# Attention with a mixture of experts on one core: GpSimd forms the query-key products of two window places an iteration ahead

## The chip, the core and the metric

The kernel runs on one core of a Trainium2 chip. The metric is the device time of one execution in microseconds (us); lower is better. The engines are named as the profile names them: PE is TensorE (PEld its weight loads), DVE is VectorE, ACT is ScalarE, POOL is GpSimd, SP is SyncE, which here only issues transfers.

## The reference

The input is 16 sequences of 512 tokens of 128 features. After a layer norm, two branches are added to the input: windowed attention (16 heads of 8 features, each token looks at itself and 3 neighbours on either side, so a window of 7 places) and a mixture of 8 experts of rank 64 with the best 2 taken per token. In short:

```
xn = layernorm(x)
q, k, v = xn @ w_q + b_q, xn @ w_k + b_k, xn @ w_v + b_v      # 16 heads x 8
scores[s, head, place] = sum over 8 features of q[s] * k[s - 3 + place]   # place 0..6
attn = softmax(scores / sqrt(8), over the places inside the sequence)
out  = sum over places of attn * v[s - 3 + place];  y_attn = out @ w_o + b_o
h = gelu(xn @ W1[e]);  y_moe = sum over the best 2 experts e of gate_e * 2 * (h @ W2[e])
result = x + y_attn + y_moe
```

All is float32.

## The kernel before

Each of the 128 partitions holds 64 consecutive tokens. They are worked in 8 groups of 8 tokens (`GROUPS`), a group in two halves of 4 tokens (`HALF`), so one half of one group is a tile of 128 partitions by 512 (`HD`, 4 tokens x 128 features). The order of the instructions on each engine is written out by hand, engine by engine, as a loop `body(t)` for t = 1 to 7 after a written-out start; semaphores join the engines. In iteration t the kernel finishes the attention of group t, forms the expert hidden values of group t+1, projects group t+2 and normalises group t+3, so five groups are in flight.

`KV` is one SBUF tensor that holds, per partition, the queries (place 8n+j for token j of group n), then the values and keys. The queries of late groups lie over values that are no longer used. `prod[0]` and `prod[1]` (128 x 7 x 512, one per half) first hold the query-key products and then the products of probabilities and values.

The steps that matter, in the order of one iteration:

- ACT `q_in(t, h)` copies the query of half h into the PSUM bank `qbank[h]`.
- DVE `products(t, h)` (L857) multiplies the query with the keys of all 7 places into `prod[h]`: 128 x 3584 elements. For h = 0 it waits until PE has summed the half before out of `prod[0]`, for h = 1 until `attention_out(t-1, 1)` has read `prod[1]` (`s_oT`). Between the two stands `low_part(t+2)` (L805), which waits for ACT to copy the transposed input of group t+2.
- The 8 products of a head must be summed into a score. For half 1 DVE does it all in `scores(t)` (L864, 448 scores). For half 0 the 448 scores are shared: PE does 3 chunks of 128 scores, DVE the last 64 in `scores_left(t)` (L871). PE needs two steps: `scores_T(t)` (L1114) sums by 8 accumulating transposes per chunk, ACT copies the sums to `scT` (L617), and PE `scores(t)` (L1122) transposes each chunk back into `qbank[0]`.
- The softmax on DVE (L894 to L966) follows, with ACT's exponentials, then `weighted(t, 0)` (L915), `choose(t+2)` (the two best experts), and `weighted(t, 1)`.
- PE `attention_out(t, h)` (L1174) sums the 7 places out of `prod[h]` by 28 transposes; `project_out` (L1194) applies `w_o`.

PE runs, per iteration: `attention_out(t-1,1)`, `project_out(t-1,0)`, `scores_T(t)`, `project_out(t-1,1)`, `scores(t)`, `gates_T(t+1)` (L1170), `project(t+2)` (L1070), `experts_out(t,0)` and `(t,1)` (L1133), six of the eight `hidden(t+1)` chunks (L1157), `attention_out(t,0)`, the other two `hidden` chunks, `transposes(t+3)` (L1055). For t = 6 and 7 there is no `project`, for t from 5 on no `transposes`, for t = 7 no `hidden` either; the last attention sums are cut in parts, after 30 transposes that only keep PE busy (L1288).

POOL runs, per iteration: `gated(t,0)` (L459: four multiplications of the hidden values with gates that a DMA has spread over the partitions), `weigh(t+1)` (L433, L448: the gates of group t+1, which `gates_T(t+1)` on PE waits for), `gated(t,1)`, two `result` additions (L424), and, for t up to 3, `scale_group(t+4)` (L377 to L407: the layer norm's scale). SP waits for the `result` additions before it stores a group and then sends the next group's gates to DRAM and back (L336, L345); `gated(t+1,0)` waits for that.

## Time and profile before

| | |
|---|---|
| median of 3 runs | 274.39 us (274.38 to 275.56) |
| the profiled execution's own time | 276.83 us |
| its span in the trace | 273.8 us |
| granted TensorE clock, mean | 0.998 |
| PE busy | 255.9 us (93%) |
| DVE busy | 257.4 us (94%) |
| ACT busy | 167.7 us (61%) |
| POOL busy | 144.7 us (53%) |

The span is what the trace covers, from the first instruction to the last; the profiled execution's own time has 3.0 us around it. PE's busy time counts overlapping matmuls once; a group's mean of one matmul (275 ns) is longer than the distance from one to the next (112 ns), because they are pipelined.

### The profile page before, as it was taken

To read this page: it belongs to the slowest core of one execution; us is meant where nothing else is said; L and a number is where in the kernel's file an instruction comes from. 1 tells how busy PE (TensorE), PEld (TensorE's weight loads), DVE (VectorE), ACT (ScalarE), POOL (GpSimd) and SP (SyncE) were. 2 spreads that over 40 slices of the span, in tenths; PEclk is the share of its full clock that TensorE was granted. 3 is DMA by queue.
4 is the path that set the end of the run, shared out by engine and by line. 5 is a ranking of instruction groups with operands and counts; after the bars stand their busy time and mean duration, and the time that the engine had idled before them with its cause. 6 is when DMAs were issued, how large, how long until landed. Compare 5 with 4: busy or idle time off the path is not lost.

```text
span 273.8 us, 5169 instructions
## 1 busy us (share of the span) xinstructions
PE 255.9 (93%) x1856; PEld 235.7 (86%) x1856; DVE 257.4 (94%) x510; ACT 167.7 (61%) x444; POOL 144.7 (53%) x174
## 2 busy tenths in 40 slices
PE   2989887898999999999999999999999999799985
PEld 2577776787999889988999899988998999699975
DVE  4969999999999999999999999998999999999993
ACT  1299987685469676768469656957563743544111
POOL 2633309902797379557954868036921695079100
PEclk9999999999999999999999999999999999999999
DMA  7755393001912670287026700491039302670102
GB/s 220 210 154 154 118 210 63 2 0 62 221 33 84 159 150 0 83 166 142 0 85 155 153 0 19 128 226 20 1 111 204 76 4 81 155 155 2 77 0 77
DMA packets 13399, 27.12 MB, mean 99 GB/s; under 512 B 1079, under 2 KB 2750, under 8 KB 13374
## 3 DMA queue, kind: packets, MB, share of 16 engines
q1 hardware_dynamic: 12940, 26.15, 38.0%
q10 hardware_dynamic: 434, 0.65, 0.7%
q8 instruction: 14, 0.23, 0.4%
q14 instruction: 11, 0.09, 0.1%
HBM read 22.34 MB, written 4.46 MB: 98 GB/s over the span
## 4 chain that ended last, share of the span: by engine, by line
PE 70%; DVE 17%; ACT 9%; DMA 1%; issue 1%; ACTq 0%; DVEq 0%
PE chain L1174 17%; PE ybank L1133 14%; PE front L1157 9%; PE front L1070 7%; PE chain L1114 5%; DVE qbank L864 4%; PE ybank L1194 3%; PE chain L1157 3%; DVE prod L857 3%; DVE prod L915 3%; PE chain L1070 3%; PE front L1055 2%; ACT hid L578 2%; DMA const_sb<-in_const_dram 1%; DVE qbank L900 1%; DVE smax L894 1%
## 5 line engine op out<-in xcount | busy, mean ns | idle before, releaser
L459 POOL TENSOR_TENSOR hid<-hid,spread_gates 128x512 f32<-128x512 f32 x64 | 80.1, 1285 | 46.4 <-DMA spread_gates<-gates_dram 35.0
L857 DVE TENSOR_TENSOR prod<-qbank,KV 128x3584 f32<-128x3584 f32 x16 | 62.2, 3886 | 1.0 <-PE chain L1174 0.9
L915 DVE TENSOR_TENSOR prod<-qbank,KV 128x3584 f32<-128x3584 f32 (+2 forms) x19 | 62.1, 3292 | 0.0
L1133 PEld LDWEIGHTS ybank<-w_sb,hid 128*128 128x128 f32 x512 | 59.7, 192 | 0.7
L1133 PE MATMUL ybank<-w_sb,hid 128*128 128x128 f32 x512 | 59.7, 275 | 0.0
L1174 PE MATMUL chain<-const_sb,prod 128*128 128x128 f32 x413 | 47.8, 273 | 2.3 <-DVE prod L915 1.6
L1174 PEld LDWEIGHTS chain<-const_sb,prod 128*128 128x128 f32 x413 | 45.7, 141 | 4.3 <-issue 1.8
L578 ACT ACTIVATE hid<-front 128x512 f32<-128x512 f32 x48 | 27.3, 593 | 7.6 <-PE front L1157 5.4
L864 DVE TENSOR_REDUCE qbank<-prod 128x448 f32<-128x3584 f32 x8 | 31.1, 3894 | 0.2
L1114 PE MATMUL chain<-const_sb,prod 128*128 128x128 f32 x192 | 22.8, 275 | 0.0
L601 ACT ACTIVATE qbank<-qbank 128x448 f32<-128x448 f32 x16 | 8.4, 528 | 23.0 <-DVE qbank L900 22.6
L414 POOL TENSOR_TENSOR group_rstd<-group_rstd,const_sb 128x8 f32<-128x8 f32 (+1 forms) x6 | 8.6, 1432 | 26.0 <-DVE group_rstd L745 26.0
L1114 PEld LDWEIGHTS chain<-const_sb,prod 128*128 128x128 f32 x192 | 22.2, 193 | 0.1
L1157 PE MATMUL front<-x_hi,w_lo 128*128 128x512 f32 x48 | 20.7, 432 | 1.6 <-ACT logit L568 1.0
L1070 PE MATMUL front<-wp_lo,x_hi 128*128 128x392 f32 x48 | 17.1, 357 | 2.6 <-DVE x_lo L805 1.7
L562 ACT ACTIVATE KV<-front 128x256 f32<-128x256 f32 x48 | 18.7, 390 | 1.4 <-PE front L1070 1.4
L517 ACT ACTIVATE xn<-X,group_shift,group_rstd 128x127 f32<-128x127 f32 x48 | 19.1, 513 | 0.0
L1157 PE MATMUL front<-x_lo,w_hi 128*128 128x512 f32 x48 | 19.0, 395 | 0.0
L1157 PE MATMUL front<-x_hi,w_hi 128*128 128x512 f32 x48 | 18.9, 394 | 0.0
L607 ACT ACTIVATE oT_sb<-chain 128x512 f32<-128x512 f32 x14 | 8.4, 598 | 15.7 <-PE chain L1174 15.7
L424 POOL TENSOR_TENSOR X<-X,oT_sb 128x512 f32<-128x512 f32 x14 | 17.7, 1286 | 0.0
L1070 PE MATMUL front<-wp_hi,x_lo 128*128 128x392 f32 x48 | 16.4, 342 | 0.0
(154 smaller groups left out, 505.6 us busy)
## 6 DMA issues: line engine op xcount, KB each, us to landing
spread_gates<-gates_dram SPq DMA_DIRECT2D x32, 512.0 KB, 8.8
X<-in_x_dram SPq DMA_DIRECT2D x7, 512.0 KB, 3.6
out_dram<-X SPq DMA_DIRECT2D x7, 512.0 KB, 2.8
X<-in_x_dram SPq DMA_DIRECT2D x2, 256.0 KB, 4.4
out_dram<-X SPq DMA_DIRECT2D x2, 256.0 KB, 2.0
prod<-in_x_dram SPq DMA_DIRECT2D x2, 168.0 KB, 4.9
prod<-in_w_dram ACTq DMA_DIRECT2D x1, 256.0 KB, 5.7
w_sb<-in_w_dram SPq DMA_DIRECT2D x1, 256.0 KB, 3.8
```

The costliest lines, as they stand in the source:

```text
L459: nc.gpsimd.tensor_tensor(hid[:, i, :], hid[:, i, :], spread_gates[:, m, h * HD:(h + 1) * HD], ALU.mult).then_inc(s_hidg, 1)
L517: last = act.activation(xn[:, j, 0:FREE], X[:, bass.ds(n * GROUP + j, 1), 0:FREE], ACT.Identity, bias=shift[:, j:j + 1], scale=rstd[:, j:j ...
L562: act.activation(spread(v, [(K0 - V0) * DIM, 2], [1, DIM]), rounds[j % 3][:, 0:2 * DIM].rearrange("p (c n) -> p c n", c=2), ACT.Copy)
L578: act.activation(hid[:, i, :], rounds[i % 3][:], ACT.Gelu).then_inc(s_hid, 1)
L857: nc.vector.tensor_tensor(prod[h][:], spread(qbank[h][:, 0:1], [0, WINDOW], [1, HD]), windows(K0, slot), ALU.mult).then_inc(s_qk, 1)
L864: nc.vector.tensor_reduce(qbank[1][:, 0:HALF * WH], spread(prod[1][:, 0, 0:1], [HEAD_DIM, HALF * WH], [1, HEAD_DIM]), AX, ALU.add).then_in ...
L915: return nc.vector.tensor_tensor(spread(prod[h][:, 0, first * DIM:first * DIM + 1], [HD, WINDOW], [HEAD_DIM, pairs], [1, HEAD_DIM]), sprea ...
L1070: last = nc.tensor.matmul(bank[:, 0:width], a, b[:, 0:width], start=i == 0, stop=i == 2)
L1114: last = nc.tensor.matmul(chain[0][:, c * P:(c + 1) * P], p, ident, is_transpose=True, start=d == 0, stop=d == HEAD_DIM - 1)
L1133: last = nc.tensor.matmul(ybank[h][:, j * DIM:(j + 1) * DIM], hid[:, h * CHUNKS + m, j * P:(j + 1) * P], w2_sb[:, m, :], start=False, stop ...
L1157: last = nc.tensor.matmul(rounds[i % 3][:], a[:, m * P:(m + 1) * P], c[:, h * HALF:(h + 1) * HALF, :], start=a is w1_lo, stop=a is w1_hi a ...
L1174: last = nc.tensor.matmul(bank[:, j * P:(j + 1) * P], prod[h][:, k, j * DIM:(j + 1) * DIM], ident, is_transpose=True, start=k == 0, stop=k ...
```

## The change

From group 2 on (`AHEAD_FROM`), places 0 and 1 of the window (`AHEAD`) are multiplied by POOL instead of DVE, for both halves, one iteration before they are needed: `products_ahead(t+1)` stands in POOL's `body(t)` behind the two `result` additions and ahead of `scale_group(t+4)`. It reads the query from `KV` (SBUF), not from `qbank`, and writes to `ahead[0]` and `ahead[1]`, which lie over the queries of groups 0 and 1 in `KV`. DVE's `products` then cover 5 places (128 x 2560). DVE's `scores` of half 1 becomes two reductions: 320 scores out of `prod[1]` and 128 out of `ahead[1]`. For half 0 PE now does 2 chunks for t from 2 on instead of 3: the first out of `ahead[0]`, the second (places 2 and 3) out of `prod[0]`; DVE's `scores_left` takes 192 scores instead of 64. Iterations 0 and 1 stay as they are.

```diff
-TURNED = 3
-TAIL = HALF * WH - TURNED * P
+TURNED = (3, 3, 2, 2, 2, 2, 2, 2)
+AHEAD = 2
+AHEAD_FROM = 2
+        ahead = [KV[:, AHEAD * HALF * h:AHEAD * HALF * (h + 1), :].rearrange("p (k j) n -> p k (j n)", k=AHEAD)
+                 for h in range(2)]
...
+            def products_ahead(n):
+
+                pool.wait_ge(s_qkv_sb, projected(n, GROUP - 1))
+                for h in range(2):
+                    if n == AHEAD_FROM:
+                        pool.wait_ge(s_q, 4)
+                    elif h == 0:
+                        pool.wait_ge(s_scT, n)
+                    else:
+                        pool.wait_ge(s_score[1], n)
+                    slot = n * GROUP + h * HALF
+                    nc.gpsimd.tensor_tensor(ahead[h][:], spread(KV[:, slot, 0:1], [0, AHEAD], [1, HD]),
+                                            spread(windows(K0, slot), [DIM, AHEAD], [1, HD]),
+                                            ALU.mult).then_inc(s_ahead, 1)
...
                 for h in range(2):
                     result(t - 1, h)
+                if AHEAD_FROM <= t + 1 < GROUPS:
+                    products_ahead(t + 1)
                 if active(t + 4):
                     scale_group(t + 4)
...
                         act.wait_ge(s_pv, 2 * n - 4)
                         act.wait_ge(s_qk, 2 * n - 4)
+                        if by_pool(n - 3):
+                            act.wait_ge(s_ahead, aheads(n - 3, 1))
...
+                n = TURNED[t] * P
+                act.activation(scT[:, 0:n], chain[0][:, 0:n], ACT.Copy).then_inc(s_scT_sb, 1)
...
+                k = by_pool(t)
                 nc.vector.tensor_tensor(
-                    prod[h][:], spread(qbank[h][:, 0:1], [0, WINDOW], [1, HD]), windows(K0, slot),
-                    ALU.mult).then_inc(s_qk, 1)
+                    prod[h][:, k:WINDOW, :], spread(qbank[h][:, 0:1], [0, WINDOW - k], [1, HD]),
+                    spread(windows(K0, slot + k), [DIM, WINDOW - k], [1, HD]), ALU.mult).then_inc(s_qk, 1)
...
+                n = by_pool(t) * HW
+                last = nc.vector.tensor_reduce(qbank[1][:, n:HALF * WH],
+                                               spread(prod[1][:, by_pool(t), 0:1],
+                                                      [HEAD_DIM, HALF * WH - n], [1, HEAD_DIM]), AX, ALU.add)
+                if n:
+                    dve.wait_ge(s_ahead, aheads(t, 1))
+                    last = nc.vector.tensor_reduce(qbank[1][:, 0:n],
+                                                   spread(ahead[1][:, 0, 0:1], [HEAD_DIM, n], [1, HEAD_DIM]),
+                                                   AX, ALU.add)
+                last.then_inc(s_score[1], 1)
...
-                pe.wait_ge(s_qk, 2 * t + 1)
...
-                for c in range(TURNED):
+                early = by_pool(t) * HW // P
+                if early:
+                    pe.wait_ge(s_ahead, aheads(t, 0))
+                for c in range(TURNED[t]):
+                    if c == early:
+                        pe.wait_ge(s_qk, 2 * t + 1)
+                    src = ahead[0] if c < early else prod[0]
```

On PE, from the end of `attention_out(t-1, 1)` to `gates_T(t+1)` in a middle iteration, the program before has these rows (`chain0`, `qbank0`, `ybank0` are PSUM banks of half 0):

```order
L1194 MATMUL ybank0<-w_out,oT_sb0 128x128 x3
L1114 MATMUL chain0<-const_sb,prod0 128x128 [waits s_oT_sb,s_qk]
L1114 MATMUL chain0<-const_sb,prod0 128x128 x23
L1194 MATMUL ybank1<-w_out,oT_sb1 128x128 [waits s_oT_sb]
L1194 MATMUL ybank1<-w_out,oT_sb1 128x128 x3
L1122 MATMUL qbank0<-const_sb,scT 128x128 [waits s_scT_sb]
L1122 MATMUL qbank0<-const_sb,scT 128x128 x2
L1170 MATMUL chain0<-const_sb,gates 128x128 [waits s_scT_sb,s_gate]
```

The changed program has, at the same place on PE:

```order
L1242 MATMUL ybank0<-w_out,oT_sb0 128x128 x3
L1160 MATMUL chain0<-const_sb,KV 128x128 [waits s_ahead,s_oT_sb]
L1160 MATMUL chain0<-const_sb,KV 128x128 x7
L1160 MATMUL chain0<-const_sb,prod0 128x128 [waits s_qk]
L1160 MATMUL chain0<-const_sb,prod0 128x128 x7
L1242 MATMUL ybank1<-w_out,oT_sb1 128x128 [waits s_oT_sb]
L1242 MATMUL ybank1<-w_out,oT_sb1 128x128 x3
L1170 MATMUL qbank0<-const_sb,scT 128x128 [waits s_scT_sb]
L1170 MATMUL qbank0<-const_sb,scT 128x128
L1218 MATMUL chain0<-const_sb,gates 128x128 [waits s_scT_sb,s_gate]
```

8 of the 24 summing transposes and 1 of the 3 transposes back are gone, the first 8 no longer wait for DVE's products, and the wait for the gates (`s_gate`) stands right behind them as before.

On POOL, behind the last `gated` of an iteration, the changed program has these rows, where `KV<-KV` is `products_ahead`:

```order
L472 TENSOR_TENSOR hid<-hid,spread_gates 128x512 [waits s_hid] x3
L437 TENSOR_TENSOR X<-X,oT_sb 128x512 [waits s_y_sb] x2
L486 TENSOR_TENSOR KV<-KV 128x1024 [waits s_scT,s_qkv_sb]
L486 TENSOR_TENSOR KV<-KV 128x1024 [waits s_score1]
L390 TENSOR_TENSOR group_mean<-group_st 128x8 [waits s_xn,s_stat]
```

Before, `group_mean`, the first step of `scale_group`, followed the two additions directly.

## Rows read from the trace of the kernel before

**Rows 1.** The page: busy time, share of the span and instructions per engine.

```profile
PE 255.9 (93%) x1856; PEld 235.7 (86%) x1856; DVE 257.4 (94%) x510; ACT 167.7 (61%) x444; POOL 144.7 (53%) x174
```

**Rows 2.** The chain of waits, pieces in order of time: start us, us, what.

```profile
101.68 2.69 PE chain L1114 x24
...
131.87 2.67 PE chain L1114 x24
...
161.81 2.69 PE chain L1114 x24
...
195.36 0.33 PE qbank L1122 x3
...
219.48 3.90 DVE prod L857
...
237.58 3.25 PE chain L1174 x28
...
245.38 3.90 DVE prod L857
```

**Rows 3.** Single lines: instructions, ns least/median/greatest, first and last start us, shapes.

```profile
L857 DVE TENSOR_TENSOR prod<-qbank,KV x16: 3880/3884/3894, 24.7 to 245.4; 128x3584 f32<-128x3584 f32 x16
...
L864 DVE TENSOR_REDUCE qbank<-prod x8: 3881/3895/3897, 43.5 to 249.3; 128x448 f32<-128x3584 f32 x8
...
L871 DVE TENSOR_REDUCE qbank<-prod x8: 678/683/689, 47.3 to 253.1; 128x64 f32<-128x512 f32 x8
...
L459 POOL TENSOR_TENSOR hid<-hid,spread_gates x64: 1256/1286/1308, 42.3 to 250.4; 128x512 f32<-128x512 f32 x64
```

**Rows 4.** Groups by shape, POOL: busy us, mean ns, idle before.

```profile
L433 POOL TENSOR_TENSOR g_sel<-g_sel,g_first 128x64 f32<-128x64 f32 x8 | 2.4, 295 | 0.6
```

**Rows 5.** Timeline of POOL in iterations 1 to 3: start us, us, what, [idle before].

```profile
83.45 2.52 POOL L424 TENSOR_TENSOR X<-X,oT_sb 128x512 f32<-128x512 f32 x2
87.50 0.21 POOL L377 TENSOR_TENSOR group_mean<-group_st 128x8 f32<-128x8 f32 x1 [1.53 <-ACT xn L517]
...
91.40 0.20 POOL L407 TENSOR_TENSOR group_shift<-group_mean,group_rstd 128x8 f32<-128x8 f32 x1
97.22 5.01 POOL L459 TENSOR_TENSOR hid<-hid,spread_gates 128x512 f32<-128x512 f32 x4 [5.62 <-DMA spread_gates<-gates_dram]
...
105.22 0.33 POOL L448 TENSOR_TENSOR gates<-g_sel 128x64 f32<-128x64 f32 x1
...
124.76 5.02 POOL L459 TENSOR_TENSOR hid<-hid,spread_gates 128x512 f32<-128x512 f32 x4 [3.35 <-DMA spread_gates<-gates_dram]
...
132.76 0.33 POOL L448 TENSOR_TENSOR gates<-g_sel 128x64 f32<-128x64 f32 x1
```

**Rows 6.** Timeline of PE's weight loads: `gates_T(3)` and `gates_T(4)`.

```profile
105.59 0.14 PEld L1170 LDWEIGHTS chain<-const_sb,gates 128*128 128x128 f32 x1 [0.24 <-POOL gates L448]
...
135.49 0.14 PEld L1170 LDWEIGHTS chain<-const_sb,gates 128*128 128x128 f32 x1
```

**Rows 7.** Timeline of iteration 4: `weigh(5)` on POOL and `gates_T(5)` on PE.

```profile
159.18 0.20 POOL L433 TENSOR_TENSOR g_first<-g_exp,const_sb 128x8 f32<-128x8 f32 x1 [1.78 <-ACT g_exp L613]
...
162.20 0.33 POOL L448 TENSOR_TENSOR gates<-g_sel 128x64 f32<-128x64 f32 x1
...
165.45 0.14 PEld L1170 LDWEIGHTS chain<-const_sb,gates 128*128 128x128 f32 x1
```

**Rows 8.** Timeline of DVE in iterations 5 and 6.

```profile
189.59 1.29 DVE L805 TENSOR_TENSOR x_lo<-front,x_hi 128x512 fp32r<-128x512 f32 x2 [0.64 <-ACT x_hi L534]
...
211.10 3.88 DVE L915 TENSOR_TENSOR prod<-qbank,KV 128x3584 f32<-128x3584 f32 x1
215.03 3.89 DVE L857 TENSOR_TENSOR prod<-qbank,KV 128x3584 f32<-128x3584 f32 x1
219.48 3.89 DVE L857 TENSOR_TENSOR prod<-qbank,KV 128x3584 f32<-128x3584 f32 x1 [0.56 <-PE chain L1174]
```

**Rows 9.** Timeline of PE: `attention_out(5, 1)`.

```profile
216.22 3.22 PE L1174 MATMUL chain<-const_sb,prod 128*128 128x128 f32 x28
```

More of the change, by code:

```diff
@@ L138, in attention_and_experts @@
         ssum = [sb(f"ssum{h}", [P, HW]) for h in range(2)]
[L139 removed]
+        scT = sb("scT", [P, max(TURNED) * P])
         oT_sb = [sb(f"oT_sb{h}", [P, HD]) for h in range(2)]
@@ L257, in attention_and_experts @@
         s_qk = sem("s_qk")
+        s_ahead = sem("s_ahead")
         s_scT = sem("s_scT")
@@ L289, in windows, with by_pool, aheads @@
             return bass.AP(a.tensor, a.offset, [list(a.ap[0]), [DIM, WINDOW], [1, HD]])
+        def by_pool(t):
+            return AHEAD if t >= AHEAD_FROM else 0
+        def aheads(t, h):
+            return 2 * (t - AHEAD_FROM) + h + 1
         def spread(a, *dims):
@@ L616, in scores_in @@
                 act.wait_ge(s_scT, t + 1)
-                act.activation(scT[:], chain[0][:, 0:TURNED * P], ACT.Copy).then_inc(s_scT_sb, 1)
+                n = TURNED[t] * P
+                act.activation(scT[:, 0:n], chain[0][:, 0:n], ACT.Copy).then_inc(s_scT_sb, 1)
             def halo_end_in():
@@ L856, in products @@
                 dve.wait_ge(s_q, 2 * t + h + 1)
+                k = by_pool(t)
                 nc.vector.tensor_tensor(
-                    prod[h][:], spread(qbank[h][:, 0:1], [0, WINDOW], [1, HD]), windows(K0, slot),
-                    ALU.mult).then_inc(s_qk, 1)
+                    prod[h][:, k:WINDOW, :], spread(qbank[h][:, 0:1], [0, WINDOW - k], [1, HD]),
+                    spread(windows(K0, slot + k), [DIM, WINDOW - k], [1, HD]), ALU.mult).then_inc(s_qk, 1)
             def scores(t):
                 dve.wait_ge(s_qk, 2 * t + 2)
-                nc.vector.tensor_reduce(qbank[1][:, 0:HALF * WH],
-                                        spread(prod[1][:, 0, 0:1], [HEAD_DIM, HALF * WH], [1, HEAD_DIM]),
-                                        AX, ALU.add).then_inc(s_score[1], 1)
+                n = by_pool(t) * HW
[8 more added lines that the diff above has]
+                last.then_inc(s_score[1], 1)
             def scores_left(t):
                 dve.wait_ge(s_score[0], t + 1)
-                nc.vector.tensor_reduce(qbank[0][:, TURNED * P:HALF * WH],
-                                        spread(prod[0][:, TURNED * P * HEAD_DIM // HD, TURNED * P * HEAD_DIM % HD:],
-                                               [HEAD_DIM, TAIL], [1, HEAD_DIM]),
+                n = TURNED[t] * P
+                nc.vector.tensor_reduce(qbank[0][:, n:HALF * WH],
+                                        spread(prod[0][:, n * HEAD_DIM // HD, n * HEAD_DIM % HD:],
+                                               [HEAD_DIM, HALF * WH - n], [1, HEAD_DIM]),
                                         AX, ALU.add).then_inc(s_score_left, 1)
@@ L1109, in scores_T @@
                     pe.wait_ge(s_gT_sb, 1)
-                for c in range(TURNED):
+                early = by_pool(t) * HW // P
[5 more added lines that the diff above has]
+                    src = ahead[0] if c < early else prod[0]
+                    first = src[:, c * P // HW:c * P // HW + 1, 0:1]
                     for d in range(HEAD_DIM):
-                        p = bass.AP(prod[0][:].tensor, c * P * HEAD_DIM + d,
-                                    [list(prod[0][:].ap[0]), [HEAD_DIM, P]])
+                        p = bass.AP(first.tensor, first.offset + d, [list(first.ap[0]), [HEAD_DIM, P]])
                         last = nc.tensor.matmul(chain[0][:, c * P:(c + 1) * P], p, ident,
@@ L1120, in scores @@
                 pe.wait_ge(s_scT_sb, t + 1)
-                for c in range(TURNED):
+                if TURNED[t] * P <= by_pool(t) * HW:
+                    pe.wait_ge(s_qk, 2 * t + 1)
+                for c in range(TURNED[t]):
                     last = nc.tensor.transpose(qbank[0][:, c * P:(c + 1) * P], scT[:, c * P:(c + 1) * P], ident)
```

1 line of the change is left out of this document (removed).

## The prediction, made before the changed kernel ran

> **What bounds the kernel now.** I read the page first. PE and DVE are both busy for over nine tenths of the span, POOL for half of it [rows 1]. So a share of busy time cannot say which of the two sets the end; the chain of waits can. In it the summing transposes of `scores_T` come at 101.68, 131.87 and 161.81 us, and nearly everything between them is PE's [rows 2]: from iteration 2 to 5 PE sets the pace, one iteration in 29.9 to 30.2 us. From 219.48 us on the chain changes: `products(6,1)` starts there when PE has freed `prod[1]`, DVE then leads to PE's `attention_out(6,0)` at 237.58, PE leads back to `products(7,1)` at 245.38, and DVE leads from there to the last sums [rows 2]. So the saving has to be read in two parts: on PE up to `attention_out(5,1)`, on DVE behind it.
>
> **What the change takes off PE.** `scores_T` took 2.69 us for 24 transposes, 0.112 each; 8 fewer save 0.90. The transposes back took 0.33 for 3; one fewer saves 0.11 [rows 2]. Together 1.01 us an iteration, with 0.9 and 1.1 as bounds, for t = 2 to 7.
>
> **What it takes off DVE, and gives back.** The reduction of 3584 elements took 3.895 us and that of 512 took 0.683, so 1.045 ns an element [rows 3]. The product of 3584 took 3.884 [rows 3]; 1024 fewer save 1.07 per half. `scores_left` grows by 1024 elements: +1.07. The split of `scores` adds one instruction: 683 ns less 512 x 1.045 leaves 0.15 us of fixed cost as the upper bound; the lower is nothing, if the second reduction starts up while the first one drains. I take the middle, 0.08. Net per iteration: -1.07 - 1.07 + 1.07 + 0.08 = -0.99.
>
> **What it adds to POOL.** No row shows a POOL multiplication of 1024 columns. 512 take 1.286 us [rows 3], 64 take 0.295 [rows 4]: 2.21 ns a column, so 2.42 us; twice the 512 is 2.57. I take 2.4, 4.8 us a pair, six pairs. Where do they lie? In iteration 1 the two `result` additions end at 85.97; `scale_group(5)` takes from 87.50 to 91.60, 4.1 us; `gated(2,0)` starts at 97.22, when its gates have landed, having idled 5.62 [rows 5]. The store and the gates' DMA on SP wait for the additions, which stay ahead of the new products, so 97.22 does not move. The products and `scale_group(5)` fill 8.9 of 11.25 us. That cover would be gone at 3.57 us a product. Behind the new instructions on POOL stands only `scale_group`, whose output ACT's `normalise` needs an iteration later. The wait for `s_ahead` on PE and DVE is then met some 10 us early (91 against 101.5 us), and the one in ACT's projection copies concerns products made three iterations earlier: both cost nothing.
>
> **Where PE's saving is taken away: iteration 2.** Behind `scores(2)` PE runs `gates_T(3)`. Its weight load started at 105.59 after 0.24 us of idling for POOL's gates [rows 6], which POOL began writing at 105.22 and ended at 105.55 [rows 5]. POOL got there from 97.22 by `gated(2,0)` and `weigh(3)` without a gap, and none of that moves. So PE comes to `gates_T(3)` 1.01 us earlier and stands 1.25 us there; iteration 2 gives PE nothing. One iteration later the gates end at 133.09 and PE loads at 135.49 [rows 5, 6]: 2.4 us to spare. In iteration 4 they end at 162.53 and PE loads at 165.45 [rows 7]. So iterations 3, 4 and 5 give their 1.01 each: 3.03 us up to `attention_out(5,1)`.
>
> **Whether DVE keeps up.** `attention_out(5,1)` must find `weighted(5,1)` done. DVE ended it at 211.10 + 3.88 = 214.98 [rows 8]; PE began at 216.22 [rows 9]. In iteration 5 DVE already waited 0.64 us for ACT's `x_hi` [rows 8], which hangs on PE's transposes; so the shorter `products(5,0)` only lengthens that wait, and from there DVE gains 1.07 (half 1), loses 1.07 (`scores_left`) and 0.08. Measured from iteration 5's start, PE comes 1.01 earlier and DVE 0.08 later: of 1.24 us of margin 0.15 is left, about the 0.14 that a signal takes (weighted(6,0) ended at 237.44, PE began at 237.58 in [rows 2]). It just fits. In iterations 3 and 4 the margins were larger.
>
> **Behind it, DVE's part.** `products(6,1)` waits for PE (0.56 us before, [rows 8]), so it comes 3.03 earlier; `products(6,0)` being shorter is worth nothing. From there to `attention_out(6,0)`: -1.07 + 1.07 + 0.08 = +0.08. From 237.58 to 245.38 the chain is PE's 7.8 us, unchanged; `products(7,0)` is covered. From `products(7,1)` to the end +0.08 again. What PE saves in iterations 6 and 7 becomes waiting.
>
> **Sum.** -3.03 + 0.16 = -2.87, so -2.9 us. The profiled execution took 276.83 us of its own (span 273.8), so 273.9 by the same measure, span 270.9. The median of the runs shown is 274.39, lower than the profiled one; the difference carries over: **271.5 us**, 1.1% less. A change within 0.5% (1.4 us) of the median is about what a measurement cannot tell from none.
>
> **A rule weighed.** The rows first: `scores`, the longest DVE instruction, stays between 3.881 and 3.897 us in all its 8 runs, and POOL's multiplications between 1.256 and 1.308, though each meets the other in some iterations and not in others [rows 3]. So the sum charges DVE nothing for 29 us more of POOL. The Trainium skill (GPSIMD Engine Reference, Specifications) says that the two share their SBUF interfaces, with contention for DVE instructions in a 2-port mode or with two SBUF inputs. DVE's products take the query from PSUM, so the rule would charge nothing either; by it the sum would suffer if they read both operands from SBUF.
>
> **The rivals.**
>
> *Iteration 2 gives something after all.* If the gates' DMA lands earlier, or PE makes up the time (DVE does get through iteration 2 sooner), one more 1.01: 270.5 us. Against it: the idle before `gates_T(3)` is in the rows. If all six iterations counted, 6.06: 268.3 us; the change of the chain at 219.48 speaks against that.
>
> *DVE becomes the bound in iterations 3 to 5.* Then an iteration saves only what DVE leaves: the margin at `attention_out(5,1)` is nearly nothing. With half of PE's saving lost in each, 1.5 less 0.16: 274.39 - 1.4 = 273.0 us. For it: the small margin, and that DVE waits at two places for PE's products, so that shifts do not add. Against it: only iteration 5 is that close.
>
> *No change.* The waits hold each other: `x_hi`, `s_oT` and the gates each take an iteration's saving. 274.3 us. Only the gates' wait is in the rows.
>
> *Slower: POOL's product costs twice what I take.* The place is ahead of `gated(2,0)`. At 5.14 us a product, two take 10.3 and `scale_group` 4.1, against 11.25: `gated(2,0)` and the gates of group 3 come 3.1 us late, and PE with them. A turn of POOL from `gated` to `gated`, 27.54 before (97.22 to 124.76, [rows 5]), becomes 97.22 to 112.99 (the additions' end, 15.8) plus 14.4 = 30.2; after two such turns the gates of group 5 are 3.1 + 2 x 2.7 = 8.5 late, of which 4.7 are to spare (2.9 of PE, and 1.8 that `weigh(5)` waited for ACT, [rows 7]). PE is 3.8 late, iteration 5 gives 1.0 back, DVE's splits take 0.16: 274.39 + 3.8 - 1.0 + 0.16 = 277.3 us. It turns from gain to loss at about 4.65 us a product (2.2 late, then 1.7 a turn, 5.6 less 4.7 is 0.9, which iteration 5 takes back). For it: both operands and the output lie in one tensor and one operand is repeated, a form no row shows. Against it: POOL's multiplications of 512 vary by 4% only.
>
> **How the numbers follow.** The forecast 0.56, with a range of its own of 271.0 to 272.1 (the bounds 0.9 and 1.1 on three iterations, 0 to 0.15 on two splits, and 0.2 for the margin in iteration 5). One more iteration 0.12; all six 0.05; DVE the bound 0.16; no change 0.05; slower 0.06. The range 270.1 to 273.3 holds the forecast, most of the second case and most of the fourth. Faster by over 0.5% (under 273.0): 0.56 + 0.12 + 0.05 + half of 0.16 = 0.81. Within 0.5%: 0.08 + 0.05 = 0.13. Slower: 0.06.
>
> **What the changed profile would show.** POOL's new line at 2.4 us, twelve times, with `gated(2,0)` still near 97.2. PE idle for over a microsecond ahead of `gates_T(3)`, at 105.6 as before. Then `scores_T` at distances of 28.9 to 29.0 us from iteration 3 on, a longer wait of DVE ahead of `products(6,1)` and `products(7,1)` (0.56 us before the first becomes about 1.5), and the distance from `products(6,1)` to `attention_out(6,0)` unchanged. The forecast is wrong if `products(t,1)` or `attention_out(t,1)` waits for DVE in iterations 3 to 5, if `gated(2,0)` is late, or if DVE's instructions become longer beside POOL's.

## The result, and the profile after

The changed kernel takes 273.52 us (median of 20 executions, 271.77 to 274.96). The kernel before took 275.25 us in the 20 executions beside it (274.11 to 277.26). The ratio, with its 95% interval, is 0.993 [0.9906, 0.9954]: 0.7% or 1.9 us less (the two medians differ by 1.7). The forecast was 2.9 us less, and 271.5 us; the time lies outside the range of 270.1 to 273.3. Of the 2.0 us between 271.5 and 273.52, 0.86 is that the kernel before itself came out at 275.25 here and not at the 274.39 from which I reckoned. The other 1.2 is the effect, which is smaller than forecast: 1.7 us by the medians, 1.9 by the ratio.

Two rows of the page after, for [rows 1]: busy time of each engine, and POOL's new line as a group.

```profile
PE 248.4 (92%) x1802; PEld 228.4 (84%) x1802; DVE 251.8 (93%) x516; ACT 166.8 (62%) x444; POOL 172.5 (64%) x186
...
L486 POOL TENSOR_TENSOR KV<-KV 128x1024 f32<-128x1024 f32 x12 | 28.2, 2380 | 0.0
```

PE lost 7.5 us of busy time and DVE 5.6, but the end moved by less. The chain of waits after (start us, us, what) stands for [rows 2]:

```profile
104.42 0.33 POOL gates L461
104.80 0.33 PE chain L1218
...
160.36 1.78 PE chain L1160 x16
...
189.31 1.78 PE chain L1160 x16
...
216.02 2.84 DVE prod L891
218.88 2.83 DVE qbank L899
221.71 1.13 DVE qbank L904
222.83 1.67 DVE qbank L913
...
234.19 3.25 PE chain L1222 x28
...
241.98 2.84 DVE prod L891
...
267.37 0.69 DVE X L983
```

`scores_T` takes 1.78 us instead of 2.69, as forecast. The two late products start at 216.02 and 241.98 instead of 219.48 and 245.38, and the distance from `products(6,1)` to `attention_out(6,0)` is 18.17 us instead of 18.10, as forecast. New is that the chain passes through POOL's gates and `gates_T(3)` (L1218). The profiled execution took 272.28 us of its own (span 270.5), against 276.83 (273.8) before. That difference, 4.55 us, is more than the medians show, so one trace of each kernel doesn't explain the result. Of the 4.55, 1.25 lies outside the spans (3.0 us around the one before, 1.8 around the one after), and 1.2 is there already when `attention_out(1,1)` starts, ahead of PE's first changed instruction.

The next table therefore holds every kernel that ran, cut at the starts of `attention_out(t-1, 1)` on PE: when it comes in iteration 2, how long iterations 2 to 5 take, and what is left from `attention_out(5,1)` to DVE's last addition. All are from one trace each; the last columns are the median time, its ratio to the kernel before, and in how many executions the mean granted clock of TensorE was below 0.9955 (for the kernel before, of the 59 executions beside the experiments).

| kernel | start | it. 2 | it. 3 | it. 4 | it. 5 | rest | median us | ratio | clock lower |
|---|---|---|---|---|---|---|---|---|---|
| before, shown | 97.57 | 30.18 | 29.95 | 29.96 | 28.56 | 54.48 | | 1 | 10 of 59 |
| before, e5 | 96.36 | 29.95 | 29.95 | 29.94 | 28.54 | 54.49 | 274.42 | 0.998 | 2 of 12 |
| changed | 96.35 | 30.62 | 29.28 | 28.95 | 27.56 | 54.61 | 273.52 | 0.993 | 13 of 20 |
| changed, e1 | 96.62 | 30.73 | 29.27 | 28.93 | 27.53 | 55.96 | 273.39 | 0.993 | 6 of 7 |
| e2 | 96.34 | 30.32 | 29.94 | 29.95 | 28.55 | 52.47 | 272.42 | 0.990 | 1 of 7 |
| e3 | 96.65 | 30.18 | 29.28 | 28.92 | 27.53 | 52.49 | 269.84 | 0.981 | 1 of 6 |
| e4 | 96.16 | 29.29 | 29.29 | 28.92 | 27.53 | 55.90 | 272.46 | 0.990 | 6 of 6 |
| e6 | 96.83 | 30.16 | 29.27 | 28.92 | 27.54 | 56.29 | 273.08 | 0.992 | 4 of 6 |
| e7 | 96.65 | 30.11 | 29.96 | 29.97 | 28.56 | 54.48 | 274.69 | 0.999 | 4 of 12 |
| e8 | 96.37 | 28.93 | 28.91 | 28.94 | 27.53 | 52.51 | 268.14 | 0.976 | 0 of 5 |
| e9 | 96.52 | 30.56 | 29.27 | 28.94 | 27.54 | 54.60 | 272.21 | 0.989 | 1 of 6 |
| e10 | 97.18 | 30.72 | 30.88 | 30.49 | 28.65 | 59.83 | 281.31 | 1.020 | 6 of 6 |
| e11 | 96.40 | 29.96 | 29.29 | 28.92 | 27.56 | 54.58 | 273.4 | 0.994 | 9 of 12 |
| e12 | 96.67 | 29.95 | 29.95 | 29.94 | 28.54 | 54.46 | 274.4 | 0.998 | 4 of 12 |

Against the second trace of before, which starts at the same place, the changed kernel's trace gains 1.86 us: +0.67 in iteration 2, -0.67, -0.99 and -0.98 in iterations 3 to 5, +0.12 behind. Two of these terms aren't the forecast's. Iteration 2 is the first. It differs from trace to trace: in the five whose instructions are the same up to its end (changed, e1, e3, e6, e9) it takes 30.16 to 30.73 us, 30.45 in the mean. In it PE waits for the gates (timeline of PE: start us, us, what, [idle before]):

```profile
102.96 0.38 PE L1170 MATMUL qbank<-const_sb,scT 128*128 128x128 f32 x2
104.80 0.33 PE L1218 MATMUL chain<-const_sb,gates 128*128 128x128 f32 x1 [1.46 <-POOL gates L461]
```

Iteration 3 is the second. ACT in it, from the first exponentials to the Gelu of the hidden values, and then PE (their timelines):

```profile
140.18 0.53 ACT L633 ACTIVATE qbank<-qbank 128x448 f32<-128x448 f32 x1 [2.74 <-DVE qbank L942]
...
143.02 3.20 ACT L547 ACTIVATE xn<-X,group_shift,group_rstd 128x127 f32<-128x127 f32 x8
146.23 1.28 ACT L610 ACT_TABLE_LOAD   x1
147.53 1.08 ACT L610 ACTIVATE hid<-front 128x512 f32<-128x512 f32 x2
...
148.18 0.50 PE L1205 MATMUL front<-x_hi,w_lo 128*128 128x512 f32 x1
```

PE issues the `hidden(4)` matmuls 0.23 us apart, the one before at 147.73; the next comes at 148.18, not at 147.96, when ACT has emptied the first bank. ACT came there without a gap from the second exponentials, and those had waited for DVE. Why DVE is later here than one iteration on is in its timeline, first of iteration 3, then of iteration 4:

```profile
138.60 0.28 DVE L761 BATCH_NORM_STATS2 group_st<-X 128x6 f32<-128x128 f32 x1
138.81 0.61 DVE L936 TENSOR_REDUCE smax<-qbank 128x64 f32<-128x448 f32 x1
139.33 0.28 DVE L761 BATCH_NORM_STATS2 group_st<-X 128x6 f32<-128x128 f32 x1
...
140.97 0.61 DVE L942 TENSOR_TENSOR qbank<-qbank,smax 128x448 f32<-128x448 f32 x1
```

```profile
168.01 0.62 DVE L936 TENSOR_REDUCE smax<-qbank 128x64 f32<-128x448 f32 x1
...
169.86 0.63 DVE L942 TENSOR_TENSOR qbank<-qbank,smax 128x448 f32<-128x448 f32 x1
```

In iteration 3 the statistics of group 7 (L761) stand between the steps of the softmax, and the second L942 starts 14.00 us after `attention_out(2,1)` (126.97); in iteration 4, which has no group left to take statistics of, 13.61 us after `attention_out(3,1)` (156.25). The Gelu follows 0.38 us later too (20.56 against 20.18 us). So in iteration 3 the chain DVE, ACT, PE ends last and not PE's own work. That it does is tested below (e4, e8); that the statistics are what delays it is read from these timelines alone, as no run moves them.

### The profile page after: what moved, and what is told of

It reads as the page before. It is cut to its first block, busy times and chain, and to the rows that moved or that the text cites. A ratio compares the mean times of both kernels' runs of the same rounds, so it can differ in the third digit from the quotient of the medians.

```text
span 270.5 us, 5088 instructions
## 1 busy us (share of the span) xinstructions
PE 248.4 (92%) x1802; PEld 228.4 (84%) x1802; DVE 251.8 (93%) x516; ACT 166.8 (62%) x444; POOL 172.5 (64%) x186
## 4 chain that ended last, share of the span: by engine, by line
PE 45%; DVE 22%; DMA 11%; ACT 11%; POOL 5%; issue 3%; SPq 2%; POOLq 0%; ACTq 0%; DVEq 0%
PE chain L1222 12%; PE ybank L1181 9%; DMA spread_gates<-gates_dram 7%; PE front L1205 7%; PE front L1112 4%; DVE qbank L899 4%; POOL hid L472 3%; DVE prod L891 3%; DVE prod L957 3%; PE chain L1205 2%; ACT xn L547 2%; DVE qbank L913 2%; DMA prod<-in_x_dram 2%; DVE qbank L942 2%; PE chain L1112 2%
## 5 line engine op out<-in xcount | busy, mean ns | idle before, releaser
L891 DVE TENSOR_TENSOR prod<-qbank,KV 128x2560 f32<-128x2560 f32 (+1 forms) x16 | 49.4, 3086 | 2.3 <-PE chain L1222 2.1
L1222 PE MATMUL chain<-const_sb,prod 128*128 128x128 f32 x413 | 47.8, 273 | 2.8 <-DVE prod L957 2.1
L1222 PEld LDWEIGHTS chain<-const_sb,prod 128*128 128x128 f32 x413 | 45.6, 141 | 4.9 <-issue 2.6
L486 POOL TENSOR_TENSOR KV<-KV 128x1024 f32<-128x1024 f32 x12 | 28.2, 2380 | 0.0
L899 DVE TENSOR_REDUCE qbank<-prod 128x320 f32<-128x2560 f32 (+1 forms) x8 | 24.7, 3093 | 0.2
L627 ACT ACTIVATE qbank<-KV 128x512 f32<-128x512 f32 x16 | 9.5, 598 | 12.9 <-DVE g_sel L869 9.6
```

Of the source, the lines that this page charges most:

```text
L486: nc.gpsimd.tensor_tensor(ahead[h][:], spread(KV[:, slot, 0:1], [0, AHEAD], [1, HD]), spread(windows(K0, slot), [DIM, AHEAD], [1, HD]), AL ...
L891: nc.vector.tensor_tensor(prod[h][:, k:WINDOW, :], spread(qbank[h][:, 0:1], [0, WINDOW - k], [1, HD]), spread(windows(K0, slot + k), [DIM, ...
L899: last = nc.vector.tensor_reduce(qbank[1][:, n:HALF * WH], spread(prod[1][:, by_pool(t), 0:1], [HEAD_DIM, HALF * WH - n], [1, HEAD_DIM]), ...
L1222: last = nc.tensor.matmul(bank[:, j * P:(j + 1) * P], prod[h][:, k, j * DIM:(j + 1) * DIM], ident, is_transpose=True, start=k == 0, stop=k ...
```

## The experiments

Three accounts were to be told apart. First, that the loss sits where the trace shows it (the gates in iteration 2, ACT in iteration 3). Second, that something general costs time: POOL's 28 us of products beside DVE's. Third, that executions differ from the traced one, by a later start or by TensorE's clock. From e2 on, an edit is against the changed kernel, if nothing else is said.

**e1, the changed kernel again**, no edit.

> The changed kernel itself, as the yardstick for the others on the same chip. Theory A (PE saves 1.0 us in iterations 4 and 5 and 0.65 in iteration 3; iteration 2 gives nothing because gates_T(3) waits for POOL; iterations 6 and 7 give nothing because DVE sets the pace there): 1.9 to 2.2 us under the kernel before, ratio 0.993. The step of the first prediction (three full iterations): 2.9 us, ratio 0.9895.

Measured: 273.39 us (272.6 to 274.88, 7 executions), 0.9929 [0.9895, 0.9964]. The iterations repeat within 0.11 us, but the rest takes 1.35 us more. At the last sums the earlier trace of the changed kernel has (timeline of PE):

```profile
258.80 1.75 PE L1222 MATMUL front<-const_sb,prod 128*128 128x128 f32 x14 [2.26 <-DVE prod L957]
260.73 1.75 PE L1222 MATMUL chain<-const_sb,prod 128*128 128x128 f32 x14 [0.19 <-DVE prod L957]
```

and e1 has:

```profile
259.16 2.08 PE L1222 MATMUL front<-const_sb,prod 128*128 128x128 f32 x14 [2.25 <-DVE prod L957]
261.09 3.06 PE L1222 MATMUL chain<-const_sb,prod 128*128 128x128 f32 x14
```

The same 14 transposes take 3.06 us instead of 1.75. The busy time by stretch of e1 (columns: stretch and its length, busy time of PE, PEld, DVE, ACT, POOL, granted clock, DMA share, GB/s) shows why:

```profile
234.00:240.00 6.00, 5.47 (x43) 5.17 (x44) 6.00 (x3) 4.07 (x8) 2.02 (x2) 1.00 1.05 228
256.00:262.00 6.00, 3.75 (x28) 3.26 (x26) 5.97 (x6) 0.38 (x1) 0.00 (x0) 0.87 0.00 0
262.00:268.00 6.00, 6.00 (x48) 6.00 (x48) 3.65 (x4) 1.04 (x3) 0.00 (x0) 0.85 0.00 0
```

The granted clock fell to its lower level (1.2 instead of 2.4 GHz) for part of the last two stretches, behind a wait of 2.25 us. In the trace above the same wait left it at 1.00. So the fall comes in some executions and not in others.

A fall also comes at another place, early in the kernel. Every trace has a wait of PE of about 1.7 us for DVE's `x_lo`, which ends near 42 us. Behind it the clock fell in e1, e3, e7 and e12, and in none of the other ten traces. PE in e3 behind that wait, and the stretch from 42 to 44 us in e3 and then in the first trace of the changed kernel:

```profile
41.83 0.62 PE L1112 MATMUL front<-wp_lo,x_hi 128*128 128x392 f32 x1 [1.66 <-DVE x_lo L838]
```

```profile
42.00:44.00 2.00, 2.00 (x7) 2.00 (x8) 2.00 (x2) 0.99 (x5) 2.00 (x3) 0.50 0.84 165
```

```profile
42.00:44.00 2.00, 2.00 (x12) 1.97 (x12) 2.00 (x2) 1.71 (x10) 2.00 (x3) 1.00 0.54 111
```

It costs little: those four start `attention_out(1,1)` at 96.62 to 96.67 us, seven of the other ten at 96.16 to 96.52. And it means that a low mean clock doesn't say where the fall was. One fall gives a mean of 0.992 to 0.994, at the last sums in e4's trace and at 41.8 us in e7's and e12's; two give 0.987 or 0.988, as in e1's trace, which has both.

Over the 27 executions of the changed kernel, the 8 with a mean clock of 1.0 took 272.7 us on average, the 13 with 0.994 took 273.5, the 6 with 0.987 or 0.988 took 274.3. These means hold falls at any place.

**e2, PE's three chunks kept**, with DVE's and POOL's part of the change.

```diff
-TURNED = (3, 3, 2, 2, 2, 2, 2, 2)
+TURNED = (3,) * GROUPS
```

> POOL still forms the two places, but PE sums three chunks in every iteration as before, so DVE's scores_left is back at 64 scores. Theory A: PE sets the pace up to attention_out(5,1), so iterations 2 to 5 gain nothing; in iterations 6 and 7 DVE sets it and loses 1.07 us in each with 0.08 given back: 2.0 us under the kernel before, the same as the change as made, by wholly other iterations. Rival B (DVE sets the pace throughout): about 2 us in each of six iterations, 10 us or more under the kernel before. Rival C (the gain of the change is PE's alone): no gain.

Measured: 272.42 us, 0.9902 [0.9868, 0.9936], no less gain than the whole change. Iterations 3 to 5 take their time of before; the trace's gain comes all from the rest, which is 2.02 us shorter than in e5's trace of before; DVE sets the pace there and `scores_left` stays short. Iteration 2 is 0.37 longer, so the trace explains 1.7 of the 2.7 us that the ratio gives; the other 1.0 is of the size by which e5's trace is short for its kernel (see how the terms add up). PE's saving and DVE's saving are worth something in different stages.

**e3, three chunks in the last two iterations only.**

```diff
-TURNED = (3, 3, 2, 2, 2, 2, 2, 2)
+TURNED = (3, 3, 2, 2, 2, 2, 3, 3)
```

> As the change, but PE sums three chunks again in iterations 6 and 7, where PE waits for DVE. Theory A: the 1.07 us that scores_left takes back from DVE in each of these two iterations is gone: 2.1 us under the changed kernel, 4.1 under the kernel before; products(7,1) starts 1.07 earlier against products(6,1). Rival (PE is the bound there too): 1.0 us an iteration slower than the changed kernel.

Measured: 269.84 us, 0.9807 [0.9772, 0.9842], 3.5 us under e1. The rest takes 52.49 instead of 54.61 us, so 2.12. The remainder fits the falls behind the two late waits being gone, which no run separates; the mean clock was lower in 1 of 6 executions, the traced one, and its fall is the early one at 41.8 us. The waits at the two late places are short (timeline of PE):

```profile
232.94 1.83 PE L1222 MATMUL chain<-const_sb,prod 128*128 128x128 f32 x15 [0.42 <-DVE prod L957]
...
256.49 1.75 PE L1222 MATMUL front<-const_sb,prod 128*128 128x128 f32 x14 [0.17 <-DVE prod L957]
```

**e4, the gates behind the projection.** PE's `gates_T(t+1)` runs after `project(t+2)`, and ACT's copy of the gates after five of the eight projection copies.

```diff
-                if active(u):
-                    gates_T(u)
                 if active(v):
                     project(v, odd)
+                if active(u):
+                    gates_T(u)
...
```

> As the change, but gates_T(t+1) stands behind project(t+2) on PE, and gates_in behind the five projection copies on ACT, so PE no longer stands waiting for POOL's gates in iteration 2 (1.5 us in the trace of the changed kernel). Theory A: 0.7 to 1.5 us under the changed kernel, the distance from attention_out(1,1) to attention_out(2,1) falls from 30.6 to about 29.4 as in iteration 3, no longer to 28.95 since ACT's chain sets it. Rival (the gates' wait covers nothing, another wait ends just as late): no difference.

Measured: 272.46 us, 0.99 [0.9867, 0.9934]. In the trace iteration 2 falls from 30.62 to 29.29 us, iteration 3 stays at 29.29. So the wait for the gates was all that held iteration 2 above iteration 3, and something else holds both 0.35 above iteration 4. The median keeps 0.9 against e1, of 1.33 by this trace or 1.16 by the mean of the five traces (30.45 to 29.29). The clock doesn't tell the two kernels apart: its mean was lower in all six executions here, in the traced one at the last sums (timeline of PE), and in six of seven in e1.

```profile
257.25 2.16 PE L1224 MATMUL front<-const_sb,prod 128*128 128x128 f32 x14 [2.25 <-DVE prod L959]
259.20 3.01 PE L1224 MATMUL chain<-const_sb,prod 128*128 128x128 f32 x14
```

**e5, the kernel before again.**

> The kernel before itself, for a second trace of it. In the one trace of it so far attention_out(1,1) starts at 97.57 us, in the traces of the changed kernel and its variants at 96.2 to 96.7, though nothing ahead of that point was changed. Theory A (this is the input transfers' own scatter, and that one trace was a late one): here it starts nearer to 96.5, the tail from there is as before, the ratio is 1.00. Rival (the changed program starts earlier by 1.2 us for a reason of its own, and that is the larger part of its gain): 97.5 again. In the tail, PE's idle time ahead of the first last sum is 1.2 us and its clock stays at full.

Measured: 274.42 us (274.0 to 276.14, 12 executions), 0.9982 [0.996, 1.0003]. `attention_out(1,1)` starts at 96.36 and not at 97.57, so the change isn't needed for those 1.2 us between the first two traces. They are there already when PE's early wait for `x_lo` ends, at 43.02 us in the first trace of before, 41.82 in e5 and 41.78 in the changed kernel's, long before POOL's first product (84.54). The gates come earlier too. POOL, start us, us, what:

```profile
95.22 5.01 POOL L459 TENSOR_TENSOR hid<-hid,spread_gates 128x512 f32<-128x512 f32 x4 [4.82 <-DMA spread_gates<-gates_dram]
...
103.22 0.33 POOL L448 TENSOR_TENSOR gates<-g_sel 128x64 f32<-128x64 f32 x1
```

The gates end 7.19 us after `attention_out(1,1)` starts; in [rows 5] it was 7.98, in the changed kernel 8.40. The same turn of POOL after (timeline of POOL):

```profile
82.08 2.50 POOL L437 TENSOR_TENSOR X<-X,oT_sb 128x512 f32<-128x512 f32 x2
84.54 4.74 POOL L486 TENSOR_TENSOR KV<-KV 128x1024 f32<-128x1024 f32 x2
...
93.16 0.20 POOL L420 TENSOR_TENSOR group_shift<-group_mean,group_rstd 128x8 f32<-128x8 f32 x1
96.45 5.00 POOL L472 TENSOR_TENSOR hid<-hid,spread_gates 128x512 f32<-128x512 f32 x4 [3.08 <-DMA spread_gates<-gates_dram]
```

POOL still idles 3.08 us for the DMA, so its own products don't hold `gated(2,0)`; the gates land later. From their transfer's issue to `gated(2,0)` it is 8.25 and 8.28 us in the two traces of before, and 8.20 to 8.97 in nine with POOL's products. The landing itself varies without these products as well: the median of the group's four transfers, from issue to landing, is 8.4, 8.7, 8.7, 9.0 and 9.0 us in the five traces in which POOL forms none by then (before, e5, e10, e11, e12), and 8.3 to 9.1 in the nine others. So a late landing needs no products; a small effect of theirs isn't excluded.

**e6, a longer bridge ahead of the last sums**: 45 transposes that only keep PE busy instead of 30.

```diff
-TAIL_WARM = 30
+TAIL_WARM = 45
```

> As the change, but 45 instead of 30 transposes keep PE busy ahead of the last sums. In one trace of the changed kernel PE waited 2.26 us there and went on at full clock; in the repeat it waited 2.25 us and the clock fell, and the last sums took 1.3 us longer. Theory D (the longer wait that the change leaves at the end lets the clock fall in a part of the executions): the wait is 0.6 us, no execution shows a granted clock of 0.987, the median is 0.5 to 1 us under the changed kernel's (ratio to before about 0.990). Rival (the clock falls for another reason): as the changed kernel, 0.993, with the same spread of clocks.

Measured: 273.08 us (271.53 to 273.93), 0.9916 [0.9885, 0.9946]. The last sums kept their clock, but in the traced execution it fell at the other wait, ahead of `attention_out(6,0)` (timeline of PE):

```profile
234.17 4.92 PE L1222 MATMUL chain<-const_sb,prod 128*128 128x128 f32 x28 [1.95 <-DVE prod L957]
```

28 transposes take 4.92 us instead of 3.25. The wait there was 1.41 us in e5's trace of before, and no fall is seen in it. The mean clock was lower in 4 of 6 executions. This experiment missed: one bridge doesn't tell, since there are two late waits.

**e9, both waits bridged**: e6, and 14 idle transposes ahead of `attention_out(6,0)`.

```diff
+                if t == GROUPS - 2:
+                    pe.wait_ge(s_gT_sb, t + 2)
+                    for _ in range(14):
+                        nc.tensor.transpose(chain[0][:, 0:P], ident, ident)
                 if active(u):
                     attention_out(t, 0)
```

> As the change, with 14 extra transposes ahead of attention_out(6,0), where PE waits 1.9 us for DVE, and 45 instead of 30 ahead of the last sums, where it waits 2.3. In the run with the longer end bridge alone the clock fell at the other of the two places, and attention_out(6,0) took 1.7 us longer. Theory D (either of these waits can let the clock fall, and they are what spreads the changed kernel's times): both waits are under 0.7 us, the time lies 0.7 to 1.2 us under the changed kernel's and scatters less, ratio to before about 0.990. Rival: 0.993 as before.

Measured: 272.21 us (271.69 to 272.98), 0.9887 [0.9857, 0.9916]. The waits are 0.41 and 0.62 us, the clock was lower in 1 of 6 executions, and the trace's rest is 54.60 us, as in the changed kernel's best trace. 272.2 is the 272.7 that the changed kernel takes without a fall, and a little less. From these two my estimate is that the falls cost the median some 0.8 to 1.2 us; the intervals of e9 and of the changed kernel still touch (0.9916 and 0.9906). The Trainium skill (TensorE: Matmul & The Clock Gate, Part 1) says that the clock is set by how busy the engine has recently been; by that rule work put into the waits should hold it. The trace agrees (1.00 in e9 at both places), and so does the count, 1 of 6 executions against 19 of 27.

**e7, POOL's products unread**: POOL multiplies as in the change, but DVE does all 7 places and PE 3 chunks, so the products count for nothing.

```diff
-TURNED = (3, 3, 2, 2, 2, 2, 2, 2)
+TURNED = (3,) * GROUPS
...
-            return AHEAD if t >= AHEAD_FROM else 0
+            return 0
```

> The kernel before with GpSimd's twelve products added and read by nobody: DVE and PE do all they did before. Theory A (28 us more of POOL cost nothing to DVE, PE or the gates' transfers): the time of the kernel before, within 0.3 us, DVE's products at 3.88 us. Rival (the products slow DVE or the transfer of the gates down, which is where a part of the forecast went): 0.5 us or more slower, gated(2,0) starts later than 11.3 us behind the end of the additions.

Measured: 274.69 us, 0.9994 [0.9974, 1.0013]. The second account falls. DVE's longest groups (line, engine, operation, shapes and count, then busy us, mean ns, idle before) in e7:

```profile
L891 DVE TENSOR_TENSOR prod<-qbank,KV 128x3584 f32<-128x3584 f32 x16 | 62.2, 3886 | 1.1 <-PE chain L1222 0.9
...
L899 DVE TENSOR_REDUCE qbank<-prod 128x448 f32<-128x3584 f32 x8 | 31.1, 3894 | 0.2
```

They are as long as in [rows 3], 3.884 and 3.895 us. The Trainium skill (GPSIMD Engine Reference, Specifications) charges contention to DVE instructions in a 2-port mode or with two SBUF inputs; the trace agrees for products that take one operand from PSUM.

**e8, three moves together**: e3, e4, and ACT's `normalise(t+3)` in two halves, the first ahead of the exponentials instead of all 8 tokens behind them.

```diff
-TURNED = (3, 3, 2, 2, 2, 2, 2, 2)
+TURNED = (3, 3, 2, 2, 2, 2, 3, 3)
...
+                if active(t + 3):
+                    normalise(t + 3, range(0, 4))
                 exponentials(t, 0)
...
                 if active(t + 3):
-                    normalise(t + 3)
+                    normalise(t + 3, range(4, 8))
```

> The change with three further edits: three chunks in iterations 6 and 7, gates_T behind project, and half of normalise(t+3) moved on ACT ahead of exponentials(t,0), where ACT idles for 2.7 us. Theory A (in iterations 2 and 3 the chain of DVE, exponentials, projection copies, normalise and Gelu holds PE's hidden chunks back): iterations 2 and 3 take 28.95 to 29.0 us each from attention_out to attention_out instead of 30.2 and 29.3, so 1.5 us under the variant with three chunks in the last two, about 268.3 us, ratio 0.975. Rival (DVE itself is what PE waits for there): iterations 2 and 3 stay at 29.3 each, 0.9 us under that variant.

Measured: 268.14 us (268.04 to 268.98), 0.9761 [0.9737, 0.9784], the fastest kernel of all. Iterations 2, 3 and 4 now take 28.93, 28.91 and 28.94 us, 1.00 to 1.04 less than in e5, the forecast's saving in full. ACT in iteration 3 (timeline):

```profile
137.67 0.86 ACT L547 ACTIVATE xn<-X,group_shift,group_rstd 128x127 f32<-128x127 f32 x2
...
141.35 1.68 ACT L547 ACTIVATE xn<-X,group_shift,group_rstd 128x127 f32<-128x127 f32 x4
143.04 1.28 ACT L611 ACT_TABLE_LOAD   x1
145.04 1.31 ACT L611 ACTIVATE hid<-front 128x512 f32<-128x512 f32 x2 [0.71 <-PE front L1210]
```

Here ACT waits 0.71 us for PE's matmuls and not PE for ACT. Up to `attention_out(5,1)` e8 differs from e4 only by the split of `normalise`, and e4 stays at 29.29 us. This shows that ACT's chain took the 0.34 us of iteration 3.

**e10, PE's part alone**: two chunks from group 2 on, no products on POOL, all 7 places on DVE.

```diff
-AHEAD_FROM = 2
+AHEAD_FROM = 99
```

> PE's part of the change alone: two chunks from iteration 2 on, but no POOL products; DVE multiplies all seven places and adds the 128 scores more. DVE's iteration grows by 1.07 us, PE's shrinks by 1.01. Theory A (PE's saving counts only as long as DVE keeps up): DVE is the bound from iteration 2 on, 29.82 + 1.07 = 30.9 us in iterations 2 and 3, 30.2 in 4 and 5, and 1.07 more in 6 and 7: 3 to 4 us slower than before, about 278.5. Rival (TensorE alone sets the pace to iteration 5): 0.9 us faster than before (3.0 off up to iteration 5, 2.1 on behind it).

Measured: 281.31 us, 1.02 [1.0164, 1.0237], slower by more than any of the expectations. What PE waited for, in all (us, times, longest):

```profile
PE front L1205 <- ACT hid L610: 5.3, 5, 1.7
...
PE front L1222 <- DVE prod L957: 3.2, 1, 3.2
PE chain L1222 <- DVE prod L957: 3.2, 2, 2.3
```

`scores_left` without shorter products makes DVE 1 us later in each iteration; PE then waits for ACT in five places, iterations 2 to 5 are longer than before by 0.1 to 0.9 us, and the rest by 5.3. In the rest, `scores_left` makes up 2.1, and in the traced execution the clock fell behind both late waits, here of 2.28 and 3.23 us; by the prices of e1 and e6 that is an estimated 3 us more. The mean clock was lower in all six executions. So DVE and PE are nearly even through the middle iterations, and PE's saving exists only because DVE is relieved too.

**e11, the change from group 3 on**, so that iteration 2 stays as before.

```diff
-TURNED = (3, 3, 2, 2, 2, 2, 2, 2)
+TURNED = (3, 3, 3, 2, 2, 2, 2, 2)
...
-AHEAD_FROM = 2
+AHEAD_FROM = 3
```

> The change from group 3 on only; iteration 2 is that of the kernel before, with three chunks and no POOL products in iteration 1. Theory A (iteration 2 gives nothing since gates_T(3) waits for POOL): the time of the changed kernel or up to 0.6 us less, the latter if POOL's products in iteration 1 are what makes the gates' transfer land later (8.7 us in the mean from issue to gated(2,0) in eight traces with them, 8.27 in two without); iteration 2 takes 29.95 to 30.2 us. Rival (iteration 2 did give its 1.0 us): 1.0 us slower than the changed kernel.

Measured: 273.4 us, 0.9942 [0.9914, 0.997], the same as the whole change. Iteration 2 takes 29.96 us, against 30.62 in the changed kernel's trace. The change in iteration 2 is worth nothing. In the traces it even costs 0.2 to 0.8 us there, but the median doesn't show that.

**e12, the two moves on the kernel before**: the order of gates and projection and the split of `normalise`, without POOL's products and with three chunks.

> The kernel before (no POOL products, three chunks) with the two moves of the fastest variant: gates_T behind project and half of normalise ahead of exponentials(t,0). Theory A (the moves only open what the change's saving runs into; before, PE is the bound by its own work): the time of the kernel before within 0.3 us, iterations of 29.95 us. Rival (the moves are worth their gain by themselves): 1.5 us under the kernel before.

Measured: 274.4 us, 0.9975 [0.9952, 0.9999]; the kernel before itself came to 0.9982 in e5. Its iterations take 29.95, 29.95 and 29.94 us, as before. The moves gain nothing by themselves: they only let the change's saving through.

## Why the prediction was wrong

**Two things took the time out of its range, and either alone would have left it inside.** The level was one: I carried the median of three executions, 274.39, over, and 20 executions of the same kernel gave 275.25. The step "the difference carries over" failed with it: the median lay 2.4 us under the profiled execution before, and 1.2 above it after. The effect was the other, 1.7 to 1.9 us instead of 2.9. In it three terms of the sum failed: the 3.03 of iterations 3 to 5, the nothing for iteration 2, and the nothing for the waits in iterations 6 and 7.

**What PE, DVE and POOL do: as forecast, but for one wait.** 1.01 us a group less on PE (0.99 and 0.98 in iterations 4 and 5; in e8, 1.00 to 1.04 from iteration 2 on), 2.37 us a product on POOL (2.4 forecast), +0.07 from `products(6,1)` to `attention_out(6,0)` (+0.08), no charge on DVE (e7). The margin at `attention_out(5,1)`, forecast at 0.15, held: iteration 5 gave 0.98. DVE in the changed kernel at this place (timeline):

```profile
208.70 3.88 DVE L957 TENSOR_TENSOR prod<-qbank,KV 128x3584 f32<-128x3584 f32 x1
...
216.02 2.83 DVE L891 TENSOR_TENSOR prod<-qbank,KV 128x2560 f32<-128x2560 f32 x1 [0.70 <-PE chain L1222]
```

`weighted(5,1)` ends at 212.58 and PE begins at 212.76, so 0.18 is left. The wait ahead of `products(6,1)` grew only from 0.56 to 0.70 us, not to about 1.5; the forecast contradicted itself there, as DVE's coming 1.09 us closer to PE, which it had just worked out, uses up the 1.07 us that `products(6,0)` is shorter. The wait ahead of `products(7,1)` is 1.41.

**The first term that failed is "iterations 3, 4 and 5 give their 1.01 each: 3.03".** They gave 0.67, 0.99 and 0.98, so 2.64. I had looked at the gates and at `attention_out` for what might stop PE, but not at ACT on the way from the exponentials to `hidden`. In iteration 3 DVE still takes the layer norm's statistics between the softmax steps, which it doesn't in iteration 4, so ACT's chain is about 0.4 us later there. e4 and e8 show that this chain held PE; that the statistics made it late is read from the timelines.

**Iteration 2: the mechanism right, the size not.** `gates_T(3)` waited for the gates, 1.46 us instead of 1.25, and the saving was lost. I took the gates' landing as fixed ("none of that moves"). Measured from `attention_out(1,1)`, the gates' end varies by 1.21 us between these three traces, and in both of before it is earlier; so iteration 2 is 0.67 us longer than in e5's trace, 0.44 than in the one shown, and 0.50 longer than in e5's by the mean of the five traces.

**The clock was not in the forecast.** I wrote that what PE saves in iterations 6 and 7 "becomes waiting", and charged nothing for it. The waits grew from 1.41 to 1.93 us and from 1.17 to 2.26, and behind them the clock fell in many executions, at 1.3 us (e1) or 1.7 us (e6) each where the trace shows one. Six traces have late waits of 1.9 us and more (changed, e1, e4, e6, e10, e11), and in four of them the clock fell there; in the other eight, with 1.4 us and less, it fell there in none. e9, with both waits filled, is 1.2 us under e1.

**How they add up.** From -2.87: +0.39 for iterations 3 to 5, +0.67 for iteration 2, -0.04 behind, -1.85 in all, the traces' gain. The measured -1.9 agrees with it, but by luck in part, as it also holds the falls of the clock, some 0.8. So without them the median would have gained about 2.7, 0.8 more than this pair of traces. e5's trace is a short execution of the kernel before: its span is 272.4 us, and the median span of the 59 executions beside the experiments is 273.5. The changed kernel's trace, at 270.5, is short too, by 0.4 against the mean of its eight executions without a fall (270.9). So the pair understates the gain by 0.7 us, which nearly closes the sum. What makes most executions of before longer than e5's stays open. One candidate is a late start of `attention_out(1,1)`, which arises before any work of the change runs. It comes at 96.36 and 97.57 in the two traces of before, 96.67 and 97.18 in the two others without POOL's products (e12, e10), and between 96.16 and 96.83 in the ten with them; with so few traces it isn't shown that the kernel before starts late more often.

**The rivals.** DVE as the bound in iterations 3 to 5 would have given 273.0, near the time, but that is luck: `attention_out` waited nowhere for DVE there, and only in iteration 3 did a chain that begins at DVE, by way of ACT, end last, for 0.34 us. That iteration 2 gives something is refuted (30.16 to 30.73 us in the five traces, 29.95 in e5's), as are a slow POOL product (2.37 us) and a saving in all six iterations (e2).

## What to carry to other kernels

A saving on the engine that sets the pace counts only up to the next engine that is almost as late; before summing it over iterations, follow in each of them every other path to that engine's next wait, ACT's as well as DMA's. Shorten work where the engine is the bound and leave it alone where it waits: PE's cut was worth 1 us an iteration in the middle and cost 2.1 us in the last two. Waiting of TensorE isn't free when it grows long enough for the clock to fall.

## What the runs showed of the hardware

The granted clock fell in part of the executions behind PE waits of 1.95 to 3.23 us that stand late in a busy kernel (traces of e1, e4, e6 and e10), and transposes then took 1.75 times as long (3.06 instead of 1.75 us for 14). With waits of 0.2 to 0.6 us at these places (e2, e3, e8, e9) a lower mean clock came in 3 of 24 executions, with the longer ones (changed, e1, e4, e11) in 34 of 45. The length of the wait isn't all: behind the early one of 1.7 us, which every trace has, the clock fell in 4 of 14, while behind the 1.4 us that the kernel before has late it fell in none of the traces. That early fall can be what the 10 of 59 executions of the kernel before with a low mean clock had (275.0 us on average, the others 275.4); in the traces of e7 and e12, which leave PE's late waits as before, the low mean is from there.

Two reductions one behind the other cost DVE 0.07 us more than one over the same elements: the second takes 1.22 us, but the instruction behind it starts 1.13 us after it began. POOL takes 2.37 us for a product of 1024 columns with both operands and the result in one tensor and one operand repeated; that is 2.1 ns for each column above 512.
